# A four-layer cross-attention stack on 8 cores: half-array products in the narrow attention, an earlier first key block, and filler products placed anew

## The chip, the cores and the metric

The kernel runs on all 8 cores of one Trainium2 chip, each core on its own eighth of the batch, with no traffic between cores. The metric is the device time in microseconds of the slowest core. Engine names: PE is TensorE (PEld its weight loads), DVE is VectorE, ACT is ScalarE, POOL is GpSimd, SP the engine whose queue issues all the DMAs.

## What is computed

64 sequences of 64 tokens and 256 channels, with a context of the same shape, go through four blocks; all is float32.

```
x = L0(x, ctx)   # 16 heads of 16: softmax(q k^T / 4, mask) v, then Wo, gate; keys/values from layernorm(ctx)
x = L1(x, ctx)   # the same with biases and a layernorm on x, then an MLP 256-1024-256 (tanh gelu)
x = L2(x, ctx)   # attention over the 64 rows of a sequence (1x1 convolutions): softmax 256x256 per sequence
x = L3(x, ctx)   # two wide cross attentions (16 heads of 128, one learned key/value each), then an MLP
```

L0 and L1 are the narrow layers (head size 16), L3 holds the wide ones (head size 128). A core has 8 sequences, called units: 512 tokens, 4 tiles of 128 tokens (`TILES`), so a tile is two units.

## The kernel before

**Precision.** Projections use three products of split operands (high times high, low times high, high times low), each of type fp32r. A weight block arrives raw from HBM, ACT writes its high part (`chain_high_part`, `kv_high_part`), then DVE (`chain_low_part`) or POOL (`kv_low_part`) writes the low part. `chain` is the row of 28 blocks of 512 KB used in order by all layers; `kv` is the row of 16 blocks (units of two heads) with the keys and values weights of L3. Attention products (scores, transposes, probabilities times values) are plain float32; the trace shows each such matmul as two records.

**Filler products.** L3's keys and values depend only on the context. They are cut in 64 pieces (`key_or_value`, four to a kv unit: two of keys, two of values), each one bank of results, and are put into earlier and later stages of PE's program by tables: `place_pieces(first, layer, steps)` says in which slot of which stage each piece stands, `place_splits` says where the high and low parts of kv and chain blocks are made. The results are kept in `STORE_UNITS` stores, of which `EARLY_UNITS` are free from the beginning; a piece of unit u waits until the attention of unit u minus `STORE_UNITS` is over. Each engine's instruction stream runs in written order, and semaphores join the engines.

**Narrow attention.** `narrow()` runs 22 slots, the same loop on each engine: L0's unit b is scored in slot b, L1's unit b in slot 11 + b. In slot n PE makes the scores of unit n (`narrow_score`), turns the probabilities of unit n - 2 (`narrow_turn`) and multiplies those of unit n - 3 with the values (`narrow_attend`); DVE scales, adds the mask and finds the row maxima (`narrow_find_max`), POOL subtracts the maxima (`narrow_shift`), ACT takes the exponent and reads the turned probabilities (`narrow_exponent`, `narrow_read_turned`). Heads are kept apart by zeros: `q_block` holds two halves of the array's rows (zeros in the other half), `k_block` holds `QH` = 4 copies of the keys, each with only one head of each half left. A unit's scores are two matmuls of 128 rows by 128 columns with 256 moving columns (L595); its attention is 8 matmuls with 64 stationary columns and 34 moving ones (L625), all into the same half of the output partitions, `HALVES[b % 2]`. The wide layer's scores (L844) are 8 matmuls per head with 64 stationary columns and 65 moving ones that go in turn into both halves of the partitions; L2's (L779) have 64 rows.

**Opening.** SP issues context, chain block 0, x transposed (into `x_norm`), `columns` (all biases and masks of heads), the mask bytes, chain block 1, the transposed context, kv block 0, then small ones. PE turns the normalised context, then makes queries of half 0, keys of both halves, queries of half 1. The value projections stand in slots 0 and 1 and need the low part of chain block 1 (DVE L1285). POOL makes the mask and splits the transposed context.

Of the kernel before, what the change touches and what calls it, by code (L numbers as in the profile page):

```python
# [6 lines left out]
CORES = 8  # L7
P = 128
# [21 lines left out]
QH = 4  # L30
# [39 lines left out]
STORE_UNITS = 6  # L70
EARLY_UNITS = 3
# [52 lines left out]
def place_splits(kind, first, layer, steps):  # L124
    for i, step in enumerate(steps):
# [3 lines left out]
place_pieces(0, "narrow", [6, 8, 9, 10, 11, 12, 13, 16, 18, 19, 20, 21])  # L129
place_pieces(12, "mlp0", [9])  # L130
place_pieces(13, "channel", [1, 1, 2, 3, 5, 6, 7])
place_pieces(20, "wide0", ["turn", "turn", "late", "first", 4, 4, 5, 5, 6, 6, 7, 7, 8, 8, 9, 9, 10, 10, 11, 11, 12, 12, 13,
                           13, 14, 14, 15, 15, 18])
place_pieces(49, "wide1", ["turn", "turn", "late", "first", "first", 0, 2, 4, 4, 5, 5, 6, 6, 8, 8])
place_splits("kv", 0, "narrow", [1, 8, 13])
place_splits("kv", 3, "mlp0", [3, 9])
place_splits("kv", 5, "channel", [8])
place_splits("kv", 6, "wide0", [2, 5, 6, 9, 10, 13, 14, 17])
place_splits("kv", 14, "wide1", [2, 4])
place_splits("chain", 0, None, ["start", "start"])  # L140
place_splits("chain", 2, "narrow", [2, 3, 7, 14, 21])
place_splits("chain", 7, "mlp0", [2, 6, 6])
place_splits("chain", 10, "channel", [9])
place_splits("chain", 11, "wide0", [3, 5, 9, 9, 10, 12, 16, 16])
place_splits("chain", 19, "wide1", [0, 4, 7, 8, 10, 11, 15])
place_splits("chain", 26, "mlp1", ["turn", 0])
# [33 lines left out]
def column_layout():  # L180

    sizes = [("in_block", QH), ("gate", 1)]
# [16 lines left out]
def cross_attention_stack(nc, a, out):  # L199
    with ExitStack() as ctx:  # L200
# [19 lines left out]
        bk_block = sbuf("bk_block", [P, KT, QH])  # L220
# [4 lines left out]
        mask_bytes, mask_bias = sbuf("mask_bytes", [P, TOK], U8), sbuf("mask_bias", [P, 2, TOK])  # L225
# [5 lines left out]
        row_max, row_sum = sbuf("row_max", [P, NARROW_DEPTH, QH * 2]), sbuf("row_sum", [P, NARROW_DEPTH, QH * 2])  # L231
        inv_sum, inv_heads = sbuf("inv_sum", [P, NARROW_DEPTH, QH * 2]), sbuf("inv_heads", [P, 2, HEADS])
# [4 lines left out]
        with ExitStack() as turn_of:  # L237
# [4 lines left out]
            headT_hi, headT_lo = (local(f"headT_{part}", KT, TOK, dtype=F32R) for part in ("hi", "lo"))  # L242
            v_block = local("v_block", UNITS, PAIRS, PAIR_COLUMNS)
            probs, probsT = local("probs", NARROW_DEPTH, HEADS // 2, SEQ), local("probsT", 2, 4, P)
            c0T_hi, c0T_lo = (local(f"c0T_{part}", KT, TOK, dtype=F32R) for part in ("hi", "lo"))
# [152 lines left out]
        def _(sp):  # L398
# [4 lines left out]
            def load_kv(u):  # L403
# [3 lines left out]
                else:  # L407
                    before = u - 1 if u <= KV_ALONE else u - 2
                    wait_count(sp, kv_low, before + 1)
# [15 lines left out]
            load_chain(0)  # L425
            sp.dma_start(given["x0"], a["xT"].rearrange("(k p) n -> p k n", p=P)).then_inc(given_loaded["x0"], 16)
            sp.dma_start(columns[:, :], a["columns"]).then_inc(columns_loaded, 16)
# [3 lines left out]
            load_kv(0)  # L431
            sp.wait_ge(channel_zeroed, 2)
# [5 lines left out]
            for place in PLACES:  # L438
# [8 lines left out]
                if place in (("narrow", 0), ("narrow", 1)):  # L447
                    swap_values(0, place[1])
                elif place in (("narrow", 9), ("narrow", 12)):
                    swap_values(1, place[1] // 3 - 3)  # L450
# [7 lines left out]
        def _(pe):  # L458
# [47 lines left out]
            def key_or_value(piece):  # L506

                u, i = piece // PIECES, piece % PIECES
                if i == 0:
                    pe.wait_ge(kv_low, u + 1)  # L510
                    if u == 0:
                        pe.wait_ge(*rest_turned("ctx")[0])
# [72 lines left out]
            def narrow_score(g, b):  # L585
                n, s = UNITS * g + b, b // 4
                if b % 4 == 0:
# [3 lines left out]
                if n > UNITS:  # L591
                    pe.wait_ge(last_keys_read, KT)
                wait_count(pe, biased, n - 1)
# [47 lines left out]
            def narrow():  # L641

                for slot in range(NARROW_SLOTS):
# [4 lines left out]
                    for g, start in enumerate(NARROW_START):  # L648
                        if 0 <= slot - start < UNITS:
                            narrow_score(g, slot - start)  # L650
# [1259 lines left out]
```

## Time and profile before

| | us |
|---|---|
| median of 3 runs | 427.72 (427.36 to 461.45) |
| the profiled execution | 427.59 |
| its span, slowest core (5) | 425.6 |
| cores | 420.5 to 425.6 |
| PE busy | 400.1 (94%) |
| DVE, ACT, POOL busy | 251.7 (59%), 244.8 (58%), 128.6 (30%) |

A group of rows in the timeline gives the start, the time from the first start to the last end, and the count of records. The ends of matmuls overlap with the next starts, so what an operation takes of PE is read from one start to the next.

### The profile page before, as it was taken

What the parts mean: (1) busy time and instruction counts of PE and PEld (TensorE: products, weight loads), DVE (VectorE), ACT (ScalarE), POOL (GpSimd) and SP (SyncE); (2) the same over time, 40 slices, a digit from 0 to 9 for tenths busy, and PEclk for the clock granted to TensorE, in tenths of its full rate; (3) what the DMA queues carried; (4) which work ended last, traced back from release to release, by engine and by line L of the source; (5) the groups of instructions that cost most, each with busy time, mean ns of one, the idle gap of its engine ahead of it and who ended that gap; (6) DMA issues with size and microseconds to landing.
All of it is one profiled execution on the core that took longest, in us unless ns stands there. A gap on an engine that the chain in (4) does not pass through costs nothing.

```text
span 425.6 us, 8257 instructions; the slowest of 8 cores (420.5 to 425.6 us)
## 1 busy us (share of the span) xinstructions
PE 400.1 (94%) x3170; PEld 351.4 (83%) x3170; DVE 251.7 (59%) x501; ACT 244.8 (58%) x458; POOL 128.6 (30%) x136
## 2 busy tenths in 40 slices
PE   6888999998999999899999999999899999999897
PEld 5877888787899767578989988898778889889897
DVE  6668678594756555746454554356464536576742
ACT  2767734835677455547654663555546455666662
POOL 3445232732040301417252351343025410111300
PEclk9689999999999999999999999999999999999999
DMA  7936050130113300402132043134110102121001
GB/s 176 280 127 197 3 148 1 37 114 2 51 53 124 122 2 0 172 27 71 57 123 75 2 174 123 51 100 158 67 52 0 51 2 68 41 92 52 0 3 49
DMA packets 9990, 32.41 MB, mean 76 GB/s; under 512 B 1312, under 2 KB 3168, under 8 KB 9952
## 3 DMA queue, kind: packets, MB, share of 16 engines
q1 hardware_dynamic: 9952, 31.88, 23.6%
q8 instruction: 26, 0.43, 0.4%
q14 instruction: 12, 0.10, 0.1%
HBM read 30.31 MB, written 0.52 MB: 72 GB/s over the span
## 4 chain that ended last, share of the span: by engine, by line
PE 60%; issue 17%; DVE 10%; POOL 5%; DMA 4%; ACT 3%; SPq 1%; POOLq 0%; DVEq 0%; ACTq 0%
PE bank L479 28%; PE bank L724 5%; PE bank L884 5%; PE bank L866 4%; PE bank L625 3%; PE bank L595 3%; DMA early_store<-in_ctxT 3%; DVE x_norm L1328 2%; PE bank L779 2%; PE bank L844 2%; POOL probs_wide L1755 2%; DMA chain_raw<-in_chain 2%; PE bank L463 1%; PE bank L856 1%; PE bank L605 1%
## 5 line engine op out<-in xcount | busy, mean ns | idle before, releaser
L1755 POOL TENSOR_TENSOR probs_wide<-exp_wide,inv_sum 128x256 f32<-128x256 f32 x32 | 20.6, 644 | 122.1 <-DVE inv_sum L1572 122.1
L1285 DVE TENSOR_TENSOR chain_lo<-chain_raw,chain_hi 128x1024 fp32r<-128x1024 f32 x28 | 45.2, 1621 | 14.9 <-ACT chain_hi L981 14.8
L1185 ACT ACTIVATE q_wide<-bank,columns 128x512 f32<-128x512 f32 x32 | 22.0, 687 | 41.9 <-PE bank L479 41.7
L479 PE MATMUL bank<-xT_hi,chain_hi 128*128 128x256 f32 (+1 forms) x148 | 39.1, 346 | 3.6 <-ACT xT_hi L1004 2.9
L479 PE MATMUL bank<-xT_lo,chain_hi 128*128 128x256 f32 (+1 forms) x148 | 37.3, 334 | 0.3 <-DVE xT_lo L1342 0.2
L479 PE MATMUL bank<-xT_hi,chain_lo 128*128 128x256 f32 (+1 forms) x148 | 36.8, 330 | 0.0
L981 ACT ACTIVATE chain_hi<-chain_raw 128x1024 fp32r<-128x1024 f32 x28 | 29.2, 1050 | 13.0 <-DMA chain_raw<-in_chain 8.4
L1712 POOL TENSOR_TENSOR kv_lo<-kv_raw,kv_hi 128x1024 fp32r<-128x1024 f32 x11 | 26.4, 2396 | 22.1 <-ACT kv_hi L987 21.8
L1691 POOL TENSOR_TENSOR rstd<-rstd,minus_half 128x2 f32<-128x2 f32 x14 | 10.2, 729 | 71.8 <-DVE rstd L1321 71.8
L479 PE MATMUL bank<-kv_hi,cT_hi 128*128 128x256 f32 x128 | 27.5, 296 | 3.5 <-DVE late_store L1299 1.3
L884 PE MATMUL bank<-chain_hi,head_hi 128*128 128x256 f32 x104 | 29.9, 288 | 0.0
L884 PE MATMUL bank<-chain_lo,head_hi 128*128 128x256 f32 x104 | 29.1, 280 | 0.0
L884 PE MATMUL bank<-chain_hi,head_lo 128*128 128x256 f32 x104 | 29.1, 280 | 0.0
L1578 DVE SCALAR_TENSOR_TENSOR head_lo<-bank,columns,head_hi 128x512 fp32r<-128x512 f32 x26 | 19.5, 749 | 15.8 <-ACT head_hi L1210 15.8
L1560 DVE TENSOR_REDUCE row_max<-bank 128x4 f32<-128x260 f32 x32 | 13.6, 424 | 25.7 <-PE bank L844 25.7
L1201 ACT ACTIVATE probsT_wide<-bank 64x256 f32<-64x256 f32 x64 | 23.9, 374 | 8.3 <-PE bank L856 7.4
L1733 POOL TENSOR_TENSOR probs<-probs,row_max 128x512 f32<-128x512 f32 x16 | 17.7, 1106 | 35.5 <-DVE row_max L1394 35.5
L479 PEld LDWEIGHTS bank<-xT_lo,chain_hi 128*128 128x128 f32 x148 | 25.3, 193 | 3.7 <-DVE xT_lo L1342 0.9
L479 PEld LDWEIGHTS bank<-xT_hi,chain_hi 128*128 128x128 f32 x148 | 23.4, 194 | 5.5 <-DVE chain_lo L1285 3.1
L479 PEld LDWEIGHTS bank<-xT_hi,chain_lo 128*128 128x128 f32 x148 | 25.4, 193 | 2.7
L479 PEld LDWEIGHTS bank<-kv_hi,cT_hi 128*128 128x128 f32 x128 | 20.4, 190 | 6.6 <-DVE late_store L1299 1.8
L479 PE MATMUL bank<-kv_lo,cT_hi 128*128 128x256 f32 x128 | 25.7, 283 | 0.0
(199 smaller groups left out, 1108.7 us busy)
## 6 DMA issues: line engine op xcount, KB each, us to landing
chain_raw<-in_chain SPq DMA_DIRECT2D x28, 512.0 KB, 4.0
kv_raw<-in_kv SPq DMA_DIRECT2D x11, 768.0 KB, 5.2
contexts<-in_kv SPq DMA_DIRECT2D x5, 768.0 KB, 4.7
v_there<-v_here SPq DMA_DIRECT2D x8, 128.0 KB, 3.7
rows<-in_rows SPq DMA_DIRECT2D x1, 640.0 KB, 10.1
contexts<-in_ctx SPq DMA_DIRECT2D x2, 256.0 KB, 3.0
x_norm<-in_xT SPq DMA_DIRECT2D x1, 512.0 KB, 8.4
early_store<-in_ctxT SPq DMA_DIRECT2D x1, 512.0 KB, 13.3
```

What stands on the lines that cost most here:

```text
L479: mm = pe.matmul(to, stationary(left, k), moving(right, k), start=(n == 0 and k == 0), stop=(n == len(parts) - 1 and k == depth - 1))
L724: mm = pe.matmul(bank[:, first:first + D], left[:, at % HIDDEN_DEPTH, i * HALF + t * P:i * HALF + (t + 1) * P], right[:, (2 * j + i) % 4, ...
L866: mm = pe.matmul(wide_head_bank(i, h)[:, t * P:(t + 1) * P], value_store(u)[:, t, h % 2 * WHD:(h % 2 + 1) * WHD], probsT_wide[:, h % 2, t, ...
L884: mm = pe.matmul(wide_out_banks[s][:, u * D:(u + 1) * D], left[:, t * P:(t + 1) * P], right[:, h % 4, :], start=(h == 0 and u == 0 and k = ...
L981: nc.scalar.activation(chain_hi[:, b % CHAIN_SLOTS, :], chain_raw[:, b % CHAIN_RAW, :], ACT.Identity).then_inc(chain_high, 1)
L1185: nc.scalar.activation(q_wide[:, h % 2, :], front[0][:, :], ACT.Identity, bias=col(f"bq_w{i}", h)).then_inc(front_read[0], 1)
L1201: nc.scalar.activation(probsT_wide[s, h % 2, :, s], turn_bank[s, 0:HALF].rearrange("p (t n) -> p t n", n=SEQ), ACT.Identity).then_inc(w_tu ...
L1285: nc.vector.tensor_tensor(chain_lo[:, at, :], chain_raw[:, b % CHAIN_RAW, :], chain_hi[:, at, :].bitcast(F32), ALU.subtract).then_inc(chai ...
L1578: nc.vector.scalar_tensor_tensor(out=low, in0=wide_head_bank(i, h)[:, :], scalar=col(f"bias_v_w{i}", h), in1=high.bitcast(F32), op0=ALU.ad ...
L1712: nc.gpsimd.tensor_tensor(kv_lo[:, at, :], raw_of(u)[:, 0:BLOCK], kv_hi[:, at, :].bitcast(F32), ALU.subtract).then_inc(kv_low, 1)
L1733: nc.gpsimd.tensor_tensor(probs[:, at, :, :], probs[:, at, :, :], top, ALU.subtract).then_inc(shifted, 1)
L1755: nc.gpsimd.tensor_tensor(probs_wide[:, h % 2, :, :], exp_wide[:, h % 2, :, 0:SEQ], inv, ALU.mult).then_inc(w_normed, 1)
```

## The change

**Scores.** `QH` falls from 4 to 2. One call of `narrow_score` now makes the scores of a tile (two units): 8 matmuls of 64 rows by 128 columns with 128 moving columns. They alternate between rows 0 to 63 with score bank 4 and rows 64 to 127 with score bank 5. Bank 4 then holds one half of the heads of both units, bank 5 the other half. The calls stand in every second slot, the first one ahead of slot 0. `q_block` and `k_block` hold half as many blocks of zeros: key copies go from 8 instructions per half of the tokens to 4 on ACT, from 4 to 2 (first keys) and 8 to 4 (last keys) on DVE; queries are written with a 0/1 scale on all 128 partitions, and q_block's zeroing on POOL is gone.

**Attention.** `narrow_attend(b)` now covers half the heads of a tile: again 8 matmuls of 64 columns with 34 moving ones, but every second one goes to the other half of the output partitions.

**Mask.** The bias is laid out for a tile, written by one 1024-element instruction for L0 in the opening and one copy for L1 in slot 3.

**Opening.** `columns` is loaded before x; PE makes keys of half 0 first; the transposed context's parts move from POOL to ACT (high) and DVE (low); kv block 0 is split in the opening; both value projections stand ahead of slot 0; chain block 2 is loaded ahead of the small inputs.

**Stores and tables.** `STORE_UNITS` goes from 6 to 8, `EARLY_UNITS` from 3 to 6; POOL makes the low part of a kv block in two halves, and a piece waits for its half only. Pieces by stage go from 12, 1, 7, 29, 15 (narrow, MLP, channel, wide 0, wide 1) to 20, 1, 7, 29, 7.

```diff
-QH = 4
+QH = 2
-STORE_UNITS = 6
-EARLY_UNITS = 3
+STORE_UNITS = 8
+EARLY_UNITS = 6
-place_pieces(0, "narrow", [6, 8, 9, 10, 11, 12, 13, 16, 18, 19, 20, 21])
+place_pieces(0, "narrow", [1, 3, 4, 5, 7, 8, 9, 10, 11, 12, 12, 13, 13, 14, 15, 16, 18, 19, 20, 21])
-place_pieces(49, "wide1", ["turn", "turn", "late", "first", "first", 0, 2, 4, 4, 5, 5, 6, 6, 8, 8])
+place_pieces(57, "wide1", ["turn", "turn", "late", "first", 2, 9, 9])
...
-            def narrow_score(g, b):
-                n, s = UNITS * g + b, b // 4
...
-                wait_count(pe, biased, n - 1)
+            def narrow_score(g, t):
+                n, s = UNITS * g + 2 * t, t // 2
...
+                wait_count(pe, biased, n)
                 for m in range(KT):
-                    mm = pe.matmul(score_banks[n % 2][:, m * HALF:(m + 1) * HALF],
-                                   q_block[:, m, b, :, :].rearrange("p h n -> p (h n)"),
-                                   k_block[:, m, b, :, :].rearrange("p h n -> p (h n)"), start=True, stop=True)
-                mm.then_inc(scored, 1)
+                    for u in range(2):
+                        for half, rows in enumerate(HALVES):
+                            first = (m * 2 + u) * P
+                            mm = pe.matmul(score_banks[half][:, first:first + P], q_block[rows, m, 2 * t + u, :, :].rearrange("p h n -> p (h n)"),
+                                           k_block[rows, m, 2 * t + u, :, :].rearrange("p h n -> p (h n)"),
+                                           start=True, stop=True)
+                            if m == KT - 1 and u == 1:
+                                mm.then_inc(scored, 1)
...
                 for m in range(KT):
-                    for half in range(2):
-                        for j in range(2):
-                            pair = m * QH + half * 2 + j
-                            mm = pe.matmul(head_banks[tile % 2][HALVES[b % 2], pair * PAIR_COLUMNS:(pair + 1) * PAIR_COLUMNS],
-                                           probsT[:, b % 2, m * 2 + j, half * SEQ:(half + 1) * SEQ], v_block[:, b, pair, :],
+                    for j in range(2):
+                        pair = m * PAIRS // KT + b % 2 * 2 + j
+                        for u in range(2):
+                            mm = pe.matmul(head_banks[tile % 2][HALVES[u], pair * PAIR_COLUMNS:(pair + 1) * PAIR_COLUMNS],
+                                           probsT[:, b % 2, m * 2 + u, j * SEQ:(j + 1) * SEQ], v_block[:, b // 2 * 2 + u, pair, :],
                                            start=True, stop=True)
...
+            load_chain(3)
+            swap_values(0, 0)
+            load_kv(1)
+            swap_values(0, 1)
...
+                for part in (slice(0, TOK), slice(TOK, BLOCK)):
+                    nc.gpsimd.tensor_tensor(kv_lo[:, at, part], raw_of(u)[:, part], kv_hi[:, at, part].bitcast(F32),
+                                            ALU.subtract).then_inc(kv_low, 1)
```

PE in slots 4 and 5 of the narrow layers before, where L595 are scores, L605 turned probabilities, L625 attention:

```order
L595 MATMUL bank<-k_block,q_block 128x256 x2
L605 MATMUL bank<-ident,probs 128x128 x4
L625 MATMUL bank<-v_block,probsT 64x34 x8
L595 MATMUL bank<-k_block,q_block 128x256 x2
L605 MATMUL bank<-ident,probs 128x128 x4
L625 MATMUL bank<-v_block,probsT 64x34 x8
```

The same engine in slots 5 and 6 of the change (L603 scores, L614 turned probabilities, L634 attention, L483 a piece of keys):

```order
L614 MATMUL bank<-ident,probs 128x128 x4
L634 MATMUL bank<-v_block,probsT 64x34 x8
L483 MATMUL bank<-kv_hi,cT_hi 128x256 x2
L483 MATMUL bank<-kv_hi,cT_lo 128x256 x2
L483 MATMUL bank<-kv_lo,cT_hi 128x256 x2
L483 MATMUL bank<-kv_hi,cT_hi 128x256 x2
L483 MATMUL bank<-kv_hi,cT_lo 128x256 x2
L483 MATMUL bank<-kv_lo,cT_hi 128x256 x2
L614 MATMUL bank<-ident,probs 128x128 x4
L634 MATMUL bank<-v_block,probsT 64x34 x8
L603 MATMUL bank<-k_block,q_block 128x128 x8
```

Scores come as one group of 8 every second slot, and pieces stand in slots that had none.

POOL between its mask work and the first softmax steps before:

```order
L1777 TENSOR_TENSOR mask_bias<-mask_bytes,minus_one 128x512
L1780 TENSOR_TENSOR mask_bias<-mask_bias,mask_scale 128x512
L1786 CAST cT_hi<-early_store 128x1024
L1789 TENSOR_TENSOR mask_bias<-mask_bias,mask_factor 128x512
L1795 TENSOR_TENSOR cT_lo<-early_store,cT_hi 128x1024
L1733 TENSOR_TENSOR probs<-probs,row_max 128x512 x2
```

and of the change:

```order
L1804 TENSOR_TENSOR mask_once<-mask_bytes,minus_one 128x512
L1807 TENSOR_TENSOR mask_once<-mask_once,mask_scale 128x512
L1815 TENSOR_TENSOR mask_bias<-mask_once,mask_factor 128x1024
L1736 TENSOR_TENSOR kv_lo<-kv_raw,kv_hi 128x512 x2
L1757 TENSOR_TENSOR probs<-probs,row_max 128x512 x2
```

The context's two instructions left POOL, and the low part of kv block 0 now stands ahead of the first shift of probabilities.

## Rows read from the trace of the kernel before

**Rows 1.** Cores: span and mean granted TensorE clock of two cores.

```profile
core 0: 420.5 us, clock 1.000
core 5: 425.6 us, clock 0.988
```

**Rows 2.** Stages: window, its length, busy us (records) by engine, granted clock, DMA share, GB/s.

```profile
0.00:21.02 21.02, 15.55 (x83) 14.73 (x83) 13.73 (x33) 10.50 (x20) 9.01 (x17) 0.84 0.84 228
21.02:35.74 14.72, 11.08 (x68) 9.51 (x68) 11.04 (x16) 10.87 (x24) 7.83 (x7) 0.88 0.36 103
35.74:107.50 71.76, 67.90 (x572) 59.29 (x572) 50.66 (x100) 41.73 (x77) 27.38 (x25) 1.00 0.25 73
...
384.00:392.00 8.00, 7.52 (x63) 7.24 (x62) 4.89 (x8) 6.29 (x12) 0.87 (x2) 1.00 0.21 69
```

**Rows 3.** Timeline of PE, slots 4 to 6: start, us, line, what, records.

```profile
38.67 1.12 PE L625 MATMUL bank<-v_block,probsT 128*64 128x34 f32 x16
39.72 1.13 PE L595 MATMUL bank<-k_block,q_block 128*128 128x256 f32 x4
40.69 0.60 PE L605 MATMUL bank<-ident,probs 128*128 128x128 f32 x4
...
42.27 1.13 PE L595 MATMUL bank<-k_block,q_block 128*128 128x256 f32 x4
43.05 0.81 PE L479 MATMUL bank<-cT_hi,kv_hi 128*128 128x512 f32 x2
...
44.62 0.60 PE L605 MATMUL bank<-ident,probs 128*128 128x128 f32 x4
```

**Rows 4.** Timeline of PE, wide scores of two heads, at two places.

```profile
185.57 1.58 PE L844 MATMUL bank<-early_store,q_wide 128*64 128x65 f32 x32
187.09 0.72 PE L479 MATMUL bank<-xT_hi,chain_hi 128*128 128x512 f32 x2
...
200.89 1.20 PE L844 MATMUL bank<-early_store,q_wide 128*64 128x65 f32 x32
202.03 0.44 PE L856 MATMUL bank<-ident,probs_wide 128*128 128x128 f32 x2
```

**Rows 5.** Timeline of PE around one score of L2, 64 rows.

```profile
145.86 0.40 PE L479 MATMUL bank<-kv_hi,cT_lo 128*128 128x256 f32 x2
146.10 0.40 PE L479 MATMUL bank<-kv_lo,cT_hi 128*128 128x256 f32 x2
146.43 1.13 PE L779 MATMUL bank<-channel_key,channel_query 64*128 64x256 f32 x4
147.49 0.51 PE L479 MATMUL bank<-kv_hi,cT_hi 128*128 128x256 f32 x2
```

**Rows 6.** Timeline of PE in the opening; idle time before, and its releaser, in brackets.

```profile
21.02 1.10 PE L595 MATMUL bank<-k_block,q_block 128*128 128x256 f32 x4
23.65 0.50 PE L479 MATMUL bank<-chain_hi,c0T_hi 128*128 128x256 f32 x2 [1.53 <-DVE chain_lo L1285]
...
33.77 1.09 PE L625 MATMUL bank<-v_block,probsT 128*64 128x34 f32 x16 [1.23 <-issue]
35.74 0.51 PE L479 MATMUL bank<-cT_hi,chain_hi 128*128 128x256 f32 x2 [0.89 <-DVE chain_lo L1285]
```

**Rows 7.** Timeline of DVE in the opening.

```profile
18.15 2.72 DVE L1354 TENSOR_SCALAR k_block<-bank,columns 128x512 f32<-128x512 f32 x4
20.79 2.81 DVE L1285 TENSOR_TENSOR chain_lo<-chain_raw,chain_hi 128x1024 fp32r<-128x1024 f32 x1
...
23.98 0.69 DVE L1390 SCALAR_TENSOR_TENSOR probs<-bank,mask_bias 128x512 f32<-128x512 f32 x1
```

**Rows 8.** Timeline of POOL in the opening.

```profile
14.22 1.04 POOL L1777 TENSOR_TENSOR mask_bias<-mask_bytes,minus_one 128x512 f32<-128x512 uint8 x1 [7.13 <-DMA mask_bytes<-in_mask]
...
20.15 2.36 POOL L1795 TENSOR_TENSOR cT_lo<-early_store,cT_hi 128x1024 fp32r<-128x1024 f32 x1
```

More of the change, by code:

```diff
@@ L446, in _ @@
                                 load_kv(u)
-                if place in (("narrow", 0), ("narrow", 1)):
-                    swap_values(0, place[1])
-                elif place in (("narrow", 9), ("narrow", 12)):
+                if place in (("narrow", 9), ("narrow", 12)):
                     swap_values(1, place[1] // 3 - 3)
@@ L648, in narrow @@
                     for g, start in enumerate(NARROW_START):
-                        if 0 <= slot - start < UNITS:
-                            narrow_score(g, slot - start)
+                        if slot and slot - start in range(0, UNITS, 2):
+                            narrow_score(g, (slot - start) // 2)
                     if slot == 13:
@@ L932, in _ @@
                 turn_normal("ctx0", s, c_norm)
-            first_queries(0)
             for s in range(2):
                 narrow_key(0, s)
-            first_queries(1)
+                first_queries(s)
+            narrow_score(0, 0)
+            for s in range(2):
+                narrow_value(0, s)
             narrow()
@@ L1231, in _ @@
             chain_high_part(0)
-            for s in range(2):
-                given_high_part("x0", s, xT_hi)
             act.wait_ge(columns_loaded, 16)
@@ L1236, in _ @@
                 turned_high("ctx0", s, c0T_hi)
+                given_high_part("x0", s, xT_hi)
+            chain_high_part(1)
             narrow_read_query(0, 0)
-            chain_high_part(1)
+            for s in range(2):
+                given_high_part("ctx", s, cT_hi)
             narrow_read_key(0, 1, range(KT * QH))
-            nc.scalar.activation(col("gate"), col("gate"), ACT.Tanh).then_inc(gate_ready, 1)
+            kv_high_part(0)
+            narrow_read_value(0, 0)
             narrow()
@@ L1607, in _ @@
             nc.vector.memset(v_block[:].rearrange("p b h n -> p (b h n)"), 0.0).then_inc(zeroed, 1)
-            for s in range(2):
-                statistics("ctx", s, c)
+            statistics("ctx", 0, c)
+            statistics("ctx", 1, c)
             for s in range(2):
@@ L1747, in narrow @@
                         add_row("mlp0", 0)
+                    if slot == 1:
+                        shift_and_learned_key(0)
+                    elif slot == 3:
+                        nc.gpsimd.tensor_copy(places[:, 1], every_unit).then_inc(mask_ready, 1)
                     split("narrow", slot)
```

160 lines of the change are left out of this document (81 added, 79 removed).

## The prediction, made before the change was run

> **What bounds the kernel now.** I read the cores first. Core 0 was granted the full 2.4 GHz throughout and took 420.5 us; core 5 had a mean of 0.988 and took 425.6 [rows 1]. Then the stages. From 35.74 us on the clock stays at its upper level and PE is busy 67.9 of 71.8 us in the narrow layers, while DVE, the next engine, has 50.7 [rows 2]. So from slot 3 on the kernel is PE's list of work. Only the opening is different: to 35.74 us PE is busy 26.6 us, and the clock averages 0.84 and 0.88, which makes about 2 x (0.16 x 21.0 + 0.12 x 14.7) = 10.2 us at 1.2 GHz. Core 0 had none of these and ended 5.1 us earlier, so a microsecond at the lower level costs half a microsecond.
>
> **Attention products.** A unit's attention takes PE from 38.67 to 39.72, 1.05 us for 16 records, 66 ns each with the way in and out [rows 3]. All 16 use the same 64 columns. Nothing in the narrow trace shows what alternation between column halves brings, but the wide scores alternate: 32 records, each with 65 moving columns instead of 34, take 1.52 us in one place and 1.14 in the other [rows 4], that is 48 and 36 ns a record. Records that are longer by their moving columns go faster, so the halves work side by side. For 16 records this gives 0.57 to 0.76 us; I take 0.66, the middle, as neither case is nearer. Saved: 16 x (1.05 - 0.66) = 6.2 us, bounds 4.6 and 7.7 (0.29 and 0.48 a unit).
>
> **Scores.** Before, a unit's scores take 0.97 and 0.78 us at two places [rows 3], mean 0.87; a tile of two, 1.74. These are four records of 256 columns. At 2.4 GHz and two passes a column (which fits the mean) a record is 0.213 us, four are 0.85. Now a tile has 16 records of 128 columns, 0.107 us each. One after the other these are 1.71 us; in two row halves side by side, 0.86. No row before alternates between row halves, so both are bounds. I take side by side, by the column halves of [rows 4]: they are the nearest rows, and here also the two streams have separate rows of the array and separate banks. Then there is the passage between full-array and half-array work. The L2 score, on 64 rows, starts 0.33 us after a pair of full-array records, where the pair ahead of it was followed after 0.24, and its four records hold PE 1.06 us where 0.85 is their own time [rows 5]: 0.09 in and 0.21 out, 0.30 for a group. A tile is then 0.86 + 0.30 = 1.16. Saved: 8 x (1.74 - 1.16) = 4.6 us. Serial it would be 8 x (1.74 - 2.01), a loss of 2.2 us. If side by side had no passage cost, it would be 7.0 saved.
>
> The Trainium skill speaks against this change here: "TensorEngine Tiling (Array Packing)", Key Properties, says that a switch of the tiling mode, not of the tile alone, drains the engine. The 0.30 us above agrees with it. By the rule without the row the saving has no price; by a reading that leaves the drain out it would be 7.0 instead of 4.6.
>
> **The opening.** Up to the first attention at 33.77 us PE waits 1.53 us at 23.65 for the low part of chain block 1, 1.23 at 33.77 and then 0.89 at 35.74 [rows 6]. What changes, by DVE's rows: key copies fall from 4 to 2 instructions of 0.68 us (2.72 to 1.36) but now stand behind the low part of chain block 1. That part took 2.81 us here, but POOL was at its own subtraction until 22.5 us [rows 7, 8], and only 1.1 us of the 2.81 lie behind that; alone I count 1.2. POOL's subtraction of the context is gone; its mask instruction of 1024 elements may still collide. The mask bytes arrive at 14.2 us as before [rows 8], two POOL instructions of 1.04 us follow, DVE's reduction ends near 17.2, the half of x that is now queued behind it near 17.9. Chain block 1's low part then ends between 19.2 and 21.4, the keys between 20.6 and 22.9. So the first scores start at 20.6 to 22.9 against 21.02: nothing is gained there, and PE has a hole of 1 to 3 us. But they are the scores of two units at once, and the value products follow without a wait. The first attention waits for values that are copied, swapped by DMA and placed. I put it at 31.8 instead of 33.77: the 1.53 us at 23.65 and the 1.23 at 33.77 fall away, less the 0.7 by which the first scores come later at the middle of their range. By then PE has also made piece 0, 1.5 us (a piece is 43.05 to 44.62 [rows 3]), with scores cheaper by 1.2 us that are counted above. Idle time saved: 2.0 + 1.5 - 1.2 = 2.3, and 0.9 of the wait at 35.74, as chain block 2 is loaded and split a slot earlier: 3.2 us. Bounds: nothing (the low part of kv block 0, 2.4 us by [rows 8], now stands ahead of the first shift on POOL, and if it is late all softmax work is), and 6 us (the waits of [rows 6], 3.7, and half of the clock's 5.1).
>
> **Pieces.** 64 pieces remain. Eight go from wide 1 to the narrow layers: 8 x 1.5 = 12 us of PE work, nearly what the two savings above (10.8) free there. That move costs nothing while both ends stay PE's. In wide 1, from 384 to 392 us where no pieces stand, PE is busy 7.52 of 8 us [rows 2]; with eight pieces fewer in some 15 us of slots the same loss of 6% instead of the 2% around it costs 0.6 us. In the narrow layers DVE has 50.7 us in 71.8 and gets four value reads more and some key copies less; POOL gets two more kv blocks on 27.4. Neither comes near PE. But a slot without a piece shrinks from 2.55 us (39.72 to 42.27 [rows 3]) by 0.39 and 0.29 to about 1.9, against 1.4 of DVE's two softmax steps (0.69 each, the first in [rows 7]); and in slot 3 POOL has the shift, the mask copy and a kv block, some 5.5 us by its rows of 1.04 for 512 and 2.36 for 1024 elements [rows 8], with PE two slots behind. I take 0.9 us of new waits. More stores, halves of low parts, bias blocks on ACT: they only let waits end earlier, and lie beside PE, so nothing.
>
> **Sum.** -6.2 - 4.6 - 3.2 + 0.6 + 0.9 = -12.5 us. From the profiled execution, 427.6 (span 425.6 and 2.0 around it; the median of the runs is 427.7), this gives 415.1.
>
> **Rivals.**
> 1. The row halves do not overlap. Then the score term is +2.2 instead of -4.6: 421.9, within 2%. For it: no row shows row halves at work together. Against it: the column halves do.
> 2. The narrow layers stop being PE's: with shorter slots, the round from score to turn over DVE, POOL and ACT (1.4 + 1.0 us and more [rows 7, 8]) and the passages from L0 to L1 set the pace, and half of the freed 10.8 us comes back as waits: 420.5. If it is the opening alone that gains nothing, 418.3.
> 3. Slower: the clock. The lower level came only in the opening, where PE had holes [rows 1, 2]. With sparse slots and a hole before the first scores it could stay low through L0. Each microsecond low costs 0.5, so it takes 25 us more of it to lose the whole gain of 12.5, and then it decides the sign. If it lasted from slot 3 to the end of L0 and half of L1, some 45 us, the time would be 415.1 + 22.5 = 437.6. Against it: from slot 3 PE has less idle, not more.
> 4. The change's order in the opening frees more than I count (the clock stays high as on core 0, another 5 us): 410.
>
> **How the numbers follow.** A measurement of this kernel tells about 2% from no change, which is 419.2 and 436.3. Chances: the forecast (411 to 418.5) 0.52; rival 1 0.13; rival 2 0.19; rival 3 0.05, of which 0.03 over 2% slower; rival 4 0.11. Faster by over 2%: 0.52 + 0.11, half of rival 2 (0.09) and a little of rival 1 (0.02) = 0.74. Within 2%: 0.23. Slower: 0.03. The range that holds 8 in 10 leaves out the slow tail and the far end of rival 4: 408 to 422.
>
> **What would show it.** The attention groups (16 records) at 0.57 to 0.76 us from start to start; the score groups (16 records) at about 1.2 us, 2.0 if serial; first attention near 32 us, PE busy over 90% from there to L1's end, which should come at about the same 105 us with 20 pieces done; the wide 1 stage shorter by 11 us. I am wrong if the narrow stage is longer than before, or if the low clock lasts beyond the opening.

## The result, and the profile after

| | before | after | after, timed again (run 10) |
|---|---|---|---|
| median of the runs, us | 427.72 | 413.40 | 410.92 |
| ratio to before, 95% interval | | 0.9646 [0.9612, 0.9680] | 0.9598 [0.9574, 0.9622] |
| profiled execution, slowest core's span | 425.6 | 410.5 (core 2) | 409.2 (core 4) |
| spans of the cores | 420.5 to 425.6 | 404.5 to 410.5 | 405.7 to 409.2 |

The change is faster by 3.5%, 413.4 us where 415.1 was forecast. One execution in four of each was slow, at a lower clock on some cores (430.31 and 461.45 us); the medians hold such executions, the ratios don't, and the changed kernel's three others have a median of 412.26. The page of the changed kernel begins so:

```profile
span 410.5 us, 8394 instructions; the slowest of 8 cores (404.5 to 410.5 us)
PE 386.1 (94%) x3234; PEld 339.7 (83%) x3234; DVE 242.6 (59%) x495; ACT 242.2 (59%) x456; POOL 127.1 (31%) x150
```

PE lost 14.0 of its 400.1 us and is still the bound. The timeline of PE on core 2 in slots 3 to 5, to be read beside [rows 3]:

```profile
36.52 0.66 PE L634 MATMUL bank<-v_block,probsT 128*64 128x34 f32 x16 [1.19 <-ACT probsT L1096]
37.11 0.50 PE L483 MATMUL bank<-cT_hi,chain_hi 128*128 128x256 f32 x2
...
38.73 1.16 PE L603 MATMUL bank<-k_block,q_block 64*128 64x128 f32 x16
39.82 0.50 PE L483 MATMUL bank<-kv_hi,cT_hi 128*128 128x256 f32 x2
...
41.36 0.60 PE L614 MATMUL bank<-ident,probs 128*128 128x128 f32 x4
41.89 0.66 PE L634 MATMUL bank<-v_block,probsT 128*64 128x34 f32 x16
42.48 0.39 PE L483 MATMUL bank<-kv_hi,cT_hi 128*128 128x256 f32 x1
```

An attention group now takes 0.59 us from start to start (36.52 to 37.11, 41.89 to 42.48), a tile's scores 1.09 (38.73 to 39.82). The opening on PE, beside [rows 6]:

```profile
21.58 2.08 PE L603 MATMUL bank<-k_block,q_block 64*128 64x128 f32 x16 [3.25 <-DVE k_block L1380]
...
29.86 1.16 PE L603 MATMUL bank<-k_block,q_block 64*128 64x128 f32 x16
30.96 0.65 PE L614 MATMUL bank<-ident,probs 128*128 128x128 f32 x4
...
34.68 0.66 PE L614 MATMUL bank<-ident,probs 128*128 128x128 f32 x4 [0.95 <-ACT probs L1090]
```

Scores start at 21.58, and the first attention only at 36.52 on this core. The stages as windows, each cut at that stage's own landmarks: core 0 of before and core 4 of after (both at the full clock) for the channel stage and wide 1.

```profile
132.90:170.70 37.80, 36.09 (x187) 25.08 (x186) 22.66 (x57) 20.07 (x52) 8.92 (x9) 1.00 0.14 43
...
304.80:398.70 93.90, 90.11 (x817) 80.80 (x817) 56.54 (x115) 56.17 (x105) 23.02 (x28) 1.00 0.12 40
```

```profile
133.50:168.20 34.70, 34.40 (x181) 23.87 (x180) 22.26 (x57) 18.48 (x50) 9.20 (x11) 1.00 0.22 75
...
297.20:383.00 85.80, 82.54 (x763) 73.36 (x762) 54.25 (x112) 54.40 (x102) 15.60 (x22) 1.00 0.16 50
```

The channel stage is 3.1 us shorter, which I had not counted, and wide 1 by 8.1. The table has the median of the eight cores at each of five points (us from the start; the experiments are explained below):

| | first attention | L1's end | channel's end | wide 1's first score | end |
|---|---|---|---|---|---|
| before | 31.1 | 105.4 | 173.9 | 308.0 | 423.8 |
| after | 32.2 | 104.3 | 170.7 | 299.7 | 407.0 |
| run 3, old pieces | 31.8 | 101.7 | 171.3 | 303.7 | 418.6 |
| run 7, three steps a slot later | 29.3 | 101.5 | 167.8 | 296.8 | 404.2 |
| run 11, the split alone later | 30.4 | 103.1 | 169.4 | 298.4 | 405.8 |

### The profile page after: what moved, and what is told of

The parts are those of the page before. It is cut to its first block, busy times and chain, and to the rows that moved or that the text cites. A ratio compares the mean times of both kernels' runs of the same rounds, so it can differ in the third digit from the quotient of the medians.

```text
span 410.5 us, 8394 instructions; the slowest of 8 cores (404.5 to 410.5 us)
## 1 busy us (share of the span) xinstructions
PE 386.1 (94%) x3234; PEld 339.7 (83%) x3234; DVE 242.6 (59%) x495; ACT 242.2 (59%) x456; POOL 127.1 (31%) x150
## 4 chain that ended last, share of the span: by engine, by line
PE 63%; issue 20%; ACT 6%; DVE 4%; POOL 4%; DMA 3%; SPq 1%; POOLq 0%; ACTq 0%; DVEq 0%
PE bank L483 32%; PE bank L891 6%; PE bank L731 5%; PE bank L873 4%; DMA chain_raw<-in_chain 3%; POOL probs_wide L1783 2%; PE bank L786 2%; PE bank L634 2%; PE bank L851 2%; PE bank L805 2%; PE bank L467 1%; PE bank L863 1%; PE bank L603 1%; ACT q_block L1050 1%; PE bank L614 1%
## 5 line engine op out<-in xcount | busy, mean ns | idle before, releaser
L1783 POOL TENSOR_TENSOR probs_wide<-exp_wide,inv_sum 128x256 f32<-128x256 f32 x32 | 19.6, 613 | 120.6 <-DVE inv_sum L1599 120.6
L1310 DVE TENSOR_TENSOR chain_lo<-chain_raw,chain_hi 128x1024 fp32r<-128x1024 f32 x28 | 39.2, 1413 | 17.7 <-ACT chain_hi L990 17.7
L1736 POOL TENSOR_TENSOR kv_lo<-kv_raw,kv_hi 128x512 fp32r<-128x512 f32 x22 | 31.1, 1437 | 30.5 <-ACT kv_hi L996 30.5
L483 PE MATMUL bank<-xT_hi,chain_hi 128*128 128x256 f32 (+1 forms) x148 | 38.8, 344 | 1.6 <-ACT q_wide L1208 0.9
L483 PE MATMUL bank<-xT_lo,chain_hi 128*128 128x256 f32 (+1 forms) x148 | 36.7, 329 | 0.1
L483 PE MATMUL bank<-xT_hi,chain_lo 128*128 128x256 f32 (+1 forms) x148 | 36.3, 327 | 0.0
L483 PE MATMUL bank<-kv_hi,cT_hi 128*128 128x256 f32 x128 | 27.7, 298 | 2.0 <-ACT early_store L1007 2.0
L1324 DVE TENSOR_TENSOR early_store<-bank,kv_shift 128x512 f32<-128x512 f32 x24 | 16.5, 686 | 21.3 <-PE bank L483 21.3
L1605 DVE SCALAR_TENSOR_TENSOR head_lo<-bank,columns,head_hi 128x512 fp32r<-128x512 f32 x26 | 19.5, 751 | 15.6 <-ACT head_hi L1233 15.6
L483 PEld LDWEIGHTS bank<-xT_lo,chain_hi 128*128 128x128 f32 x148 | 24.9, 190 | 3.1 <-DVE xT_lo L1367 0.5
L483 PEld LDWEIGHTS bank<-xT_hi,chain_lo 128*128 128x128 f32 x148 | 25.1, 191 | 2.7
L483 PEld LDWEIGHTS bank<-xT_hi,chain_hi 128*128 128x128 f32 x148 | 23.2, 191 | 3.3 <-issue 2.0
L873 PE MATMUL bank<-probsT_wide,early_store 128*128 128x128 f32 x192 | 25.5, 276 | 0.3 <-DVE head_lo L1605 0.2
L483 PE MATMUL bank<-kv_hi,cT_lo 128*128 128x256 f32 x128 | 25.7, 282 | 0.0
```

Of the source, the lines that this page charges most:

```text
L483: mm = pe.matmul(to, stationary(left, k), moving(right, k), start=(n == 0 and k == 0), stop=(n == len(parts) - 1 and k == depth - 1))
L873: mm = pe.matmul(wide_head_bank(i, h)[:, t * P:(t + 1) * P], value_store(u)[:, t, h % 2 * WHD:(h % 2 + 1) * WHD], probsT_wide[:, h % 2, t, ...
L1310: nc.vector.tensor_tensor(chain_lo[:, at, :], chain_raw[:, b % CHAIN_RAW, :], chain_hi[:, at, :].bitcast(F32), ALU.subtract).then_inc(chai ...
L1324: nc.vector.tensor_tensor(value_store(u)[:, 2 * half:2 * half + 2, :], bank_of_piece(PIECES * u + 2 + half)[:, :].rearrange("p (t n) -> p ...
L1605: nc.vector.scalar_tensor_tensor(out=low, in0=wide_head_bank(i, h)[:, :], scalar=col(f"bias_v_w{i}", h), in1=high.bitcast(F32), op0=ALU.ad ...
L1736: nc.gpsimd.tensor_tensor(kv_lo[:, at, part], raw_of(u)[:, part], kv_hi[:, at, part].bitcast(F32), ALU.subtract).then_inc(kv_low, 1)
```

## The experiments

The labels in the expectations carry the runs' numbers. Run 10 is the changed kernel once more; its 410.92 is the base for differences of 1 to 3 us, beside the 413.40 of the first timing (the two intervals overlap). Below, "the median core" is a row of the table above: the median of the eight cores at that point of the profiled execution.

**1. Attention's column halves one after the other.**

```diff
+                for u in range(2):
                     for m in range(KT):
                         for j in range(2):
-                            for u in range(2):
```

> The changed kernel with one loop of the attention products reordered: the four matmuls that go to the lower half of the output partitions come first, then the four of the upper half; the same 8 matmuls, all results the same. Theory A (the two column halves of the array work side by side only when neighbours in the program alternate): a group of 16 records, 0.59 us in the changed kernel, goes back to about 0.95 to 1.05 us, and with 16 groups on PE's path the kernel is 5.8 to 7.4 us slower than the changed one, about 418.5 to 420. Rival B (the engine reorders far enough by itself, or the shorter groups come from something else): the group stays near 0.6 to 0.75 us and the time near 413 to 415.

415.55 us, 0.9705 [0.9650, 0.9761]. The same 16 records, in PE's timeline:

```profile
45.10 0.91 PE L634 MATMUL bank<-v_block,probsT 128*64 128x34 f32 x16
45.94 1.16 PE L603 MATMUL bank<-k_block,q_block 64*128 64x128 f32 x16
```

0.84 us a unit instead of 0.59. Sixteen units make 4.0, and the median core ends 4.4 later: less than the 5.8 to 7.4 expected, but the group is longer than in the changed kernel by an edit that changes the order alone. So it is the alternation between the halves that pays, and PE's list hands it through to the end. What was not expected: 0.84 is also less than the 1.05 of [rows 3], where all 16 records used one half.

**2. The scores' row halves one after the other.**

```diff
+                for half, rows in enumerate(HALVES):
                     for m in range(KT):
                         for u in range(2):
-                            for half, rows in enumerate(HALVES):
```

> The changed kernel with one loop of the scores reordered: all four matmuls of rows 0 to 63, then all four of rows 64 to 127; the same work and results. Theory A (row halves overlap when they alternate): a score group of 16 records, 1.09 us now, takes 1.8 to 2.0 us, eight groups cost 5.7 to 7.3 us more, about 418.5 to 420.5. Rival B (the gain comes from narrower matmuls alone, not from overlap): group and time as in the changed kernel, about 413. A third outcome: the group is longer but the first half's scores are ready sooner for DVE, so that less than 4 us shows in the time.

414.85 us, 0.9688 [0.9644, 0.9732].

```profile
46.15 1.71 PE L603 MATMUL bank<-k_block,q_block 64*128 64x128 f32 x16
47.79 0.65 PE L614 MATMUL bank<-ident,probs 128*128 128x128 f32 x4
```

A tile takes 1.64 against 1.09: the row halves do work side by side. Eight tiles make 4.4 us, the median core ends 2.8 later, so this is the third outcome. About 1.0 of the difference is seen: behind three of the groups of L1 PE waits in the changed kernel (1.34, 1.51 and 1.43 us to the next start), and the longer group of 1.64 fills that wait.

**3. The pieces back where they were.** The piece tables and those of the kv splits are before's; the cheaper products stay.

```diff
-place_pieces(0, "narrow", [1, 3, 4, 5, 7, 8, 9, 10, 11, 12, 12, 13, 13, 14, 15, 16, 18, 19, 20, 21])
+place_pieces(0, "narrow", [6, 8, 9, 10, 11, 12, 13, 16, 18, 19, 20, 21])
...
```

> The changed kernel with the placement of the 64 filler pieces of the kernel before (12 in the narrow layers, 1, 7, 29, and 15 in wide 1) and its places of the kv splits after the first. Theory A (PE's work list is the bound in every stage, so a move costs nothing by itself, and the order of the narrow softmax round has slack): the narrow stage gets 10 to 11.8 us shorter, wide 1 and the way to it 11 to 12 us longer, in total 1 to 4 us slower than the changed kernel (416), by the waits at the passages that the new places fill. Rival B (the freed PE time in the narrow layers turns into waits for DVE, POOL and ACT unless pieces fill it): the narrow stage gets only 4 to 8 us shorter and the total is 5 to 9 us slower, 418 to 422, nearly as slow as before.

423.47 us, 0.9871 [0.9823, 0.9920]. L1's end comes only 2.6 us before that of the changed kernel, although 8 pieces (12 us) are gone from the narrow layers. Two windows there, of this run and then of the changed kernel, both core 4 at the full clock:

```profile
61.00:101.00 40.00, 33.94 (x358) 28.78 (x357) 27.50 (x58) 23.43 (x44) 17.34 (x17) 1.00 0.12 34
```

```profile
58.00:102.00 44.00, 40.23 (x410) 34.54 (x406) 28.29 (x59) 24.55 (x46) 20.26 (x21) 1.00 0.17 51
```

PE's busy share is 85% against 91%. Its waits between 30 and 101 us on that core:

```profile
PE bank L605 <- DVE probs L1418: 2.2, 2, 1.1
PE bank L469 <- DVE x_norm L1355: 1.4, 2, 0.8
PE bank L616 <- ACT probs L1092: 1.2, 2, 0.6
PE bank L485 <- DVE early_store L1326: 1.2, 1, 1.2
PE bank L605 <- ACT q_block L1052: 1.2, 2, 1.0
```

Without fill PE waits for the softmax round over DVE, POOL and ACT. That is not all of it. Up to L1's end the median core of this run has 6.0 us more of PE's gaps than the changed kernel (19.2 and 13.2) and 6.9 us more at the lower clock (13.7 and 6.8), which cost some 3.4 by the half microsecond for each that the prediction worked out: together the 9.4 us by which 12 us of work less became only 2.6. On all eight cores the lower level lasts 6.8 us somewhere between 28 and 41 us. Core 4 of this run and of the changed kernel there:

```profile
30.00:40.00 10.00, 7.79 (x84) 6.85 (x84) 5.63 (x11) 4.51 (x10) 3.07 (x3) 0.74 0.34 98
```

```profile
30.00:40.00 10.00, 9.55 (x124) 8.86 (x124) 7.24 (x13) 5.44 (x10) 7.14 (x8) 1.00 0.42 126
```

The channel stage takes 39.2 us here, against 34.7 in the changed kernel and 37.8 before, with a wait of 2.0 us that neither of those has (core 4):

```profile
PE bank L797 <- DVE channel_probs L1552: 2.0, 1, 2.0
PE bank L485 <- ACT early_store L1009: 0.9, 1, 0.9
```

Everything but the places of pieces and kv splits is worth 5.2 us at the end of the median core (423.8 to 418.6), and the new places the rest, 11.6: about 9 in the narrow layers, as gaps and clock, and about 3 in the MLP and the channel stage together, less one, as wide 0 and wide 1 get only 10.9 us longer for the 12 us of pieces. The run moves the pieces and the kv splits of all stages at once, so it does not tell which table did what in the channel stage.

**4. Keys ahead of chain block 1**, on ACT (the query read behind which the key reads stand) and DVE (the key copies).

```diff
-            chain_low_part(1)
             first_keys()
+            chain_low_part(1)
...
```

> The changed kernel with two swaps in the opening: DVE copies the first keys ahead of the low part of chain block 1 (they don't need it), and ACT reads the first queries ahead of that block's high part. Theory A (the changed kernel's hole of 3.2 us before its first scores comes from the keys waiting behind a low part that collides with POOL's mask instruction, 2.9 instead of 1.2 us): first scores 2.5 to 3 us earlier, first attention 2 to 3 us earlier, the kernel 1.5 to 3 us faster, about 410 to 411.5. Rival B (another thing sets the pace in the opening, the arrival of the blocks from HBM and the wait for chain block 2's high part): the hole moves to the value products, time unchanged within 0.5 us.

411.44 us, 0.9607 [0.9577, 0.9637]: the same as run 10. The hole before the first scores is gone, but there was little to win: the 3.25 us belong to core 2, three of the eight cores had no wait there at all, and the first scores start at 19.5 us on the median core instead of 19.6. The first attention comes at 33.1 us (median core) instead of 32.2. What bounds it is something else.

**5 and 9. The channel table alone, put into the kernel before and taken out of the changed one.**

```diff
-place_pieces(13, "channel", [1, 1, 2, 3, 5, 6, 7])
+place_pieces(13, "channel", [1, 2, 3, 4, 6, 7, 9])
```

> The kernel before with one line changed: the channel stage's seven pieces stand at [1, 2, 3, 4, 6, 7, 9] instead of [1, 1, 2, 3, 5, 6, 7]. No work is added or removed. The channel stage is 3.1 us shorter in the changed kernel (37.8 to 34.7 us by its start and end, median of the cores) with seven pieces in both. Theory A, the placement did it: this run takes 2 to 3.5 us less than before (424.2 to 425.7 beside 427.7), and the stage takes 34.5 to 35.5 us. Theory B, the stage is shorter for something that comes with it from elsewhere (one more low part done early, more units stored): no change within 1 us, stage at 37.5 or more.

426.23 us beside 428.56 for before, 0.9955 [0.9934, 0.9976], which is 1.9 us. The stage takes 35.8 us instead of 37.8. Before, PE waited twice in it:

```profile
PE bank L463 <- DVE x_norm L1328: 0.9, 1, 0.9
PE bank L479 <- ACT late_store L998: 0.8, 1, 0.8
```

With the new table it waits nowhere in it.

> The changed kernel with the channel stage's pieces back at [1, 1, 2, 3, 5, 6, 7]; the complement of e5_channel_table. Theory A, placement: 2 to 3.5 us slower than the changed kernel (415.4 to 416.9), the channel stage at 37 to 38 us instead of 34.7. Theory B, something else: no change, stage at 35.

415.12 us, 0.9671 [0.9601, 0.9741], too wide to settle it alone; the trace does: the stage takes 36.2 us instead of 34.7, and one of the waits is back:

```profile
PE bank L483 <- ACT early_store L1007: 0.9, 1, 0.9
```

So the table is worth 1.5 to 2.0 of the 3.1 us. The rest is no gain: the changed kernel has one value piece (6 records, 1.5 us) fewer inside this window and one more in the MLP ahead of it, which is 1.0 us longer. MLP and channel stage together are 2.1 us shorter.

**6. Keys first, and three steps a slot later.** As run 4, and as run 7 below.

> The changed kernel with the keys copied ahead of chain block 1 on ACT and DVE (as in e4_keys_first), and with three steps of the first slots one slot later: the second value-side query read of ACT from slot 1 to 2, the bias blocks from slot 2 to 3, the split of chain block 2 from slot 1 to 2. Theory A, the first attention waits behind ACT's and DVE's lists in slots 0 and 1 (in e4_keys_first PE had its first attention at 33.1 us with scores at 19.5): first attention at 30 to 31.5 us, and the time 1 to 3 us under the changed kernel's 413.4, 410.4 to 412.4. Theory B, what is put off only makes slot 2 and 3 late: first attention earlier, but L1's end not, 412.5 to 414.5.

408.40 us, 0.9541 [0.9525, 0.9558], first attention at 30.1 us on the median core. The runs 7, 11 and 12 take it apart.

**8. Queries first again**, with x loaded ahead of `columns` and split first.

```diff
+            first_queries(0)
             for s in range(2):
                 narrow_key(0, s)
-                first_queries(s)
+            first_queries(1)
...
```

> The changed kernel with the kernel before's order in the opening: x is loaded and split ahead of the columns and the context, and the first queries stand ahead of the keys on PE. All else is as in the changed kernel. The forecast's theory, keys first is worth about 2 us of the 3.2 counted for the opening: this run is 2 to 3 us slower, 415.4 to 416.4. The rival, the order is worth nothing, because the first attention waits for the low part of chain block 1, the swap and the softmax round, which are the same: within 1 us of 413.4, with the first attention within 1 us of the changed kernel's.

410.34 us, 0.9600 [0.9561, 0.9639]: nothing, against 410.92. The order of keys and queries isn't what the opening waits for.

**7. Only the three steps a slot later.**

```diff
-place_splits("chain", 2, "narrow", [1, 7, 8, 21, 21])
+place_splits("chain", 2, "narrow", [2, 7, 8, 21, 21])
...
-                    elif slot == 1:
+                    elif slot == 2:
                         narrow_read_query(0, 1)
-                    elif slot == 2:
+                    elif slot == 3:
                         bias_blocks()
```

> The changed kernel with only the second part of e6_opening_slots: the second value-side query read from slot 1 to 2, the bias blocks from slot 2 to 3, the split of chain block 2 from slot 1 to 2. The keys stay behind chain block 1, as in the changed kernel. e4_keys_first (the first part alone) had its first attention 0.9 us later than the changed kernel, both together 2.1 us earlier. Theory A, the slot moves are what counts and the place of the keys is nothing: first attention at 30 to 30.5 us, time 408 to 409.5. Theory B, each needs the other, since a hole of 3 us before the first scores (PE waiting for the key copies) stays: first attention at 31 to 32.5, time 410 to 413, and on some cores the lower clock a second time.

407.14 us, 0.9523 [0.9499, 0.9547], the fastest of all: 3.8 us under the changed kernel beside it.

**11 and 12. The split alone, and the other two alone.** Run 11 has the first two lines of the diff of run 7, run 12 the others.

> The changed kernel with one of the steps of e7_slots_only alone: chain block 2 is split in slot 2 instead of slot 1. Theory A, the early split is what made the first attention late (the forecast counted 0.9 us gained for it): its parts on ACT (1.05 us) and DVE (1.2 us) stand ahead of the second unit's softmax work, and with it gone the first attention comes 2 to 3 us sooner, 407 to 408.5 beside 410.9 for the changed kernel. Theory B, ACT's list is what is late, and the query read of 1.6 us that stays in slot 1 keeps it so: 409.5 to 411.

408.73 us, 0.9542 [0.9520, 0.9565].

> The changed kernel with the rest of e7_slots_only: the second value-side query read in slot 2 instead of 1 and the bias blocks in slot 3 instead of 2; chain block 2 is split in slot 1 as in the changed kernel. Theory A (the early split): 410 to 411. Theory B (ACT's query read): 407 to 408.5, first attention 2 to 3 us sooner.

410.30 us, 0.9591 [0.9571, 0.9610]: nothing alone. The first attention comes at 32.2 us in the changed kernel, at 32.3 in run 12 and at 30.4 in run 11 (median core). So the early split of chain block 2 is what made it late. With all three steps it comes at 29.3, and run 7 ends 1.6 us before run 11; their two intervals overlap, and what the other two steps add once the split is out of the way was not separated further. DVE's timeline of the changed kernel (core 2) shows how:

```profile
25.71 0.69 DVE L1421 TENSOR_REDUCE row_max<-probs 128x8 f32<-128x512 f32 x1
32.20 1.23 DVE L1310 TENSOR_TENSOR chain_lo<-chain_raw,chain_hi 128x1024 fp32r<-128x1024 f32 x1 [5.80 <-ACT chain_hi L990]
33.34 0.68 DVE L1416 SCALAR_TENSOR_TENSOR probs<-bank,mask_bias 128x512 f32<-128x512 f32 x1
```

and ACT's in the same stretch:

```profile
29.88 0.63 ACT L1090 ACTIVATE probs<-probs 128x512 f32<-128x512 f32 x1
30.53 0.69 ACT L1007 ACTIVATE early_store<-bank,columns 128x512 f32<-128x512 f32 x1
31.12 1.05 ACT L990 ACTIVATE chain_hi<-chain_raw 128x1024 fp32r<-128x1024 f32 x1
```

The second tile's scores are done at 30.96. DVE's softmax step for them (L1416) is queued behind the low part of chain block 2 (L1310), this waits 5.80 us for ACT's high part, and that stands behind the exponent of slot 0 and a store. Core 2 is the slowest core, the only one at the lower clock from 21.0 to 27.8 us; on the others the wait is 3.3 to 4.4 us. With the split in slot 2 (run 11, core 4) the same step starts 1.19 us after its scores' first start at 28.24, instead of 3.48 after 29.86:

```profile
29.43 0.69 DVE L1416 SCALAR_TENSOR_TENSOR probs<-bank,mask_bias 128x512 f32<-128x512 f32 x1 [4.04 <-PE bank L603]
...
33.04 1.23 DVE L1310 TENSOR_TENSOR chain_lo<-chain_raw,chain_hi 128x1024 fp32r<-128x1024 f32 x1 [0.62 <-ACT chain_hi L990]
```

This holds on every core: the step starts 3.5 to 4.0 us after its scores on the eight cores of the changed kernel and of run 12, and 1.19 after on all eight of run 11 and of run 7. What the early split was to save comes back in run 11, and is cheap beside it (core 4):

```profile
PE bank L483 <- DVE chain_lo L1310: 1.0, 1, 1.0
```

**The changed kernel again.**

> The changed kernel as it is, once more, beside the others: the base for the differences of 1 to 3 us. If the place of queries and keys in the opening is worth nothing, it takes 410 to 412 here, like e8_queries_first (410.34); if keys first costs, it stays at 413 to 414.

410.92 us, 0.9598 [0.9574, 0.9622].

## Why the prediction came out as it did

The time is within the range and 1.7 us under the forecast (4.2 with run 10), but that is partly luck: the opening, priced at 3.2 us, failed, new waits in the narrow layers cost more than was taken, and gains that it left out or took too small made up for both.

**Attention: right in mechanism, under-sized.** 0.59 us a unit, where 0.66 was taken and 0.57 was the lower bound: 7.4 us saved instead of 6.2. The near end of [rows 4] (36 ns a record) was the better neighbour; here it is 37. Run 1 shows that the halves are the cause.

**Scores: right, slightly under-sized.** 1.09 us a tile, 0.86 for the products by the prediction's working and 0.23 for the passage where [rows 5] gave 0.30: 5.2 us saved instead of 4.6. The single records of the group at 38.73 show it: two records start 7 ns apart, one pair 0.112 us after the other, and the first and the last pair take 0.21, 0.10 more each. Run 2 excludes rival 1. The Trainium skill's rule on a switch of the tiling mode ("TensorEngine Tiling (Array Packing)", Key Properties) agrees with these 0.23 us as far as they are a drain, and on this kernel it doesn't outweigh the gain of 0.55 from the two streams.

**The opening: this step failed.** It counted 3.2 us, of which 2.3 up to the first attention and "0.9 of the wait at 35.74, as chain block 2 is loaded and split a slot earlier". The first attention came at 32.2 us on the median core, 1.1 later than before (31.1), not 2.0 earlier. PE had two pieces (3.0 us) done by then that it hadn't before; in both kernels the scores of four units were done (16 and 32 records), and they cost 1.3 less, which is counted above. So the stretch gained 3.0 - 1.3 - 1.1, about 0.6 us instead of 2.3. The 0.9 us of the wait at 35.74 did go away, but its price was left out: splitting earlier costs 2.2 us of time (run 11; 1.2 on the median core), and the three steps together 3.8 (run 7). So that term had the wrong sign. I had priced the earlier split by who waits for its result, and hadn't named what stands behind it on DVE, where it waits itself. That POOL's mask work would slow chain block 1's low part was right: 2.89 us at 17.23 in the changed kernel, against 1.23 for the same instruction at 32.20. The first scores were no part of the failure: they start at 19.6 us on the median core, before at 20.7. Putting the low part behind the keys (run 4) closed core 2's hole of 3.25 us and gained nothing, and the order of keys and queries, on which the 31.8 us rested, is worth nothing either (run 8).

**Pieces: right in the main, the new waits under-sized.** "That move costs nothing while both ends stay PE's": nearly so, because the pieces themselves keep PE busy there. Run 3 shows rival 2's mechanism at work where they are missing. From the first attention to L1's end PE's gaps grew from 4.8 to 6.3 us on the median core, although the 0.9 of the wait at 35.74 is gone from them: 2.4 of new waits where 0.9 was taken; core 4's largest of them is one that I had not looked for, pieces that wait for ACT to empty their bank:

```profile
PE bank L483 <- ACT early_store L1007: 3.3, 4, 1.3
PE bank L634 <- ACT probsT L1096: 1.2, 1, 1.2
```

L1's end came at 104.3 us for the forecast "same ~105", by 1.1 earlier. Wide 1 got 8.1 us shorter and not 11; the rest of the eight pieces left wide 0, which is 5.2 shorter (wide 1's first pieces stand ahead of its first score).

**Left out: the tables within the stages.** I counted the pieces by stage and read no wait in the channel stage. The new channel table removes 1.5 to 2.0 us (runs 5 and 9). In wide 0 and wide 1 PE's idle time falls too, by these rows of wide 0 and the wide 1 rows shown above from 7.6 to 6.2 us (length less PE's busy time), 1.4 of gain where 0.6 of loss was expected; which of the new places does that was not tried.

```profile
170.70:304.80 134.10, 130.31 (x1054) 114.75 (x1052) 69.26 (x136) 73.98 (x127) 45.56 (x45) 1.00 0.27 94
```

```profile
168.20:297.20 129.00, 126.08 (x1038) 112.65 (x1036) 65.19 (x134) 71.49 (x124) 46.80 (x53) 1.00 0.19 66
```

Left out as well: the clock behind the first attention. From there to L1's end the kernel before takes 72.8 us on the two cores that stay at the upper level and 74.0 to 74.5 on the six others; the changed kernel takes 71.4 on five cores and 72.8 on the three with the lower level in that stretch. The median core (74.3 and 71.4) so gains about 1.5 us that is clock and no work of PE.

**Sum.** Attention 7.4, scores 5.2, opening 0.6, narrow waits -1.5, channel 1.7, wide 1.4, clock 1.5: 16.3 us, of the 16.8 by which the median core ends earlier. About half a microsecond is left unexplained, no more than these terms are rough by. The timed gains, 14.3 and 16.4, are those of the slowest core, and it is what comes before L1's end that decides which core is slowest: from there on every stage takes the same on all eight cores of the changed kernel, within 0.1 us. The granted clock between 28 and 38 us of two cores of the changed kernel:

```profile
28.00:38.00 10.00, 7.85 (x62) 6.53 (x60) 5.39 (x10) 6.87 (x16) 4.49 (x5) 0.83 0.61 157
```

```profile
28.00:38.00 10.00, 8.20 (x93) 7.49 (x94) 7.36 (x16) 6.01 (x15) 7.28 (x8) 1.00 0.43 124
```

The first is core 7 (408.7 us at the end), the second core 4 (404.5). In the changed kernel three of the eight cores are at 0.83 there and PE is busy 7.5 to 8.2 us of the ten, without a difference between those three (7.46 to 7.85) and the others (7.47 to 8.20); in run 7 PE is busy 9.4 to 9.5 and all eight have 1.00, as this row of its core 1:

```profile
28.00:38.00 10.00, 9.47 (x99) 8.38 (x99) 8.05 (x14) 8.41 (x19) 6.28 (x6) 1.00 0.52 160
```

**Rivals.** 1 (rows don't overlap) fell to run 2. 2 is real where the fill is missing (run 3), and did not decide. 3 (the clock low for long) didn't come in the changed kernel; in run 3, with sparse slots, it came for a short time on every core. 4 had the right place: what the opening still held came with runs 7, 6 and 11, which give 407.1 to 408.7.

## What to carry to other kernels

When a step that waits for another engine is moved earlier in an in-order stream, price it by what is queued behind it, not by who wants its result: here a 1.2 us instruction, one slot early, held the softmax for over 2 us. And when the bounding engine's work in one stage gets cheaper, the saving exists only if something fills the place: here all the rest of the change gave 5 of 17 us, and the new places of pieces and kv splits gave the others, some 9 of them in the narrow layers, where the pieces fill PE's waits and where the lower clock lasted longer without them. Then read the waits stage by stage before and after; a table of places can hold one or two microseconds that no count of the work shows.

## What was not expected of the hardware

Two row halves one after the other took 1.64 us a tile (run 2), less than the 1.71 worked out for 16 records without any overlap or passage; and two column halves one after the other took 0.84 us (run 1), less than the 1.05 of one half alone. So even one switch in the middle of a group saves something. The single records show how. In run 2 the record that carries the first half's semaphore increment, the last of its eight, is the 11th of the 16 to start, in all eight groups of cores 0, 4 and 6: three records of the second half, which stand behind it in the program, start ahead of it. The first of them starts 6 ns after the first half's fifth (group at 46.15). In run 1 the starts have the same rhythm (5 ns after the fifth, group at 45.10). So PE does not keep the written order of starts between the two halves; here it reached ahead by three records, and written in turn the halves overlap throughout.

DVE's low part of 1024 elements took 2.89 us beside POOL's 1024-element mask instruction, which started first (17.14 to 19.04), and 1.23 without it: it ended 1.08 us after POOL's. In run 7 (core 1) the same two instructions meet the other way round, and POOL's is the long one:

```profile
17.66 2.80 POOL L1815 TENSOR_TENSOR mask_bias<-mask_once,mask_factor 128x1024 f32<-128x1024 f32 x1 [1.48 <-DVE mask_factor L1648]
```

```profile
17.48 1.22 DVE L1310 TENSOR_TENSOR chain_lo<-chain_raw,chain_hi 128x1024 fp32r<-128x1024 f32 x1
```

In these two cases the one that started first kept its time, and the other took longer: DVE by 1.66 us where POOL still needed 1.81, POOL by 0.90 where DVE still needed 1.04.
